# Scaling all eight heads on VectorE, with softmax shares and slot numbers in PSUM, and register loads moved up

### What does this kernel compute?

```python
alpha = e / (e_sum[dst] + 1e-10)                 # one share per edge and head
msg = h_src * alpha[:, :, None]                  # h_src: gathered rows, 8 x 64
out = jnp.zeros((n, h_, d_), x.dtype).at[dst].add(msg)
```

### Which lines change?

ScalarE's part of the loop is removed: VectorE scales all 8 heads (128x1024) in one instruction per item. Each `share` also writes the shares to PSUM, over the totals, and the scaling of the first 79 items reads them there. `places` reads the row of numbers 0 to 127 from a copy in PSUM. The 15 `value_load`s stand right behind the words' computation, early in VectorE's program, where they stood behind the first `share`, ahead of the loop.

```diff
--- before.py
+++ after.py
@@ -64,7 +64,6 @@
     BANKS = (0, 1, 2, 3, 7)
     SB = 4
     SHARES = [(0, 1), (1, 2)] + [(c, c + 2) for c in range(2, CC, 2)]
-    SHARE_AT = {CB * c0: n for n, (c0, _) in enumerate(SHARES)}
     SHARE_BY = {max(CB // 2 * c0 - 4, 0): n for n, (c0, _) in enumerate(SHARES) if n}
     FULLC = NE // P
     REST = NE - FULLC * P
@@ -77,7 +76,7 @@
     NCOL = NPAIR + NOV + 1
     LNG = [(0, 2), (2, 4), (4, 7), (7, NT)]
     ROUND = 1.5 * 2 ** 23
-    HV = H - 2
+    HV = H
     NSH = -(-NPAD // 512)
     WB = 3
     SKIP = 1 << 20
@@ -650,18 +649,6 @@
                 act.wait_ge(s("pe_p"), n + 1)
                 act.copy(p_rows[:, b0:b1, :, :], ps[:, 4 + n, 0:(b1 - b0) * P].rearrange("p (b c h) -> p b c h", b=b1 - b0, c=CC)
                          ).then_inc(s("p_raw"), 1)
-            for k in range(NCX):
-                if k in SHARE_AT:
-                    act.wait_ge(s("p_done"), SHARE_AT[k] + 1)
-                if k == NM:
-                    act.wait_ge(s("px_in"), 16 * NX)
-                act.wait_ge(landed[sem_of[k // 2]], 32 * turn_of[k // 2])
-                for h in range(HV, H):
-                    o = act.activation(slot(k)[:, h * HD:(h + 1) * HD], slot(k)[:, h * HD:(h + 1) * HD], ACT.Copy,
-                                       scale=p_c[:, k, h:h + 1])
-                if k % 2:
-                    o.then_inc(s("act_msg"), 1)
-
             def root(g):
                 act.wait_ge(s("gnn_var"), g + 1)
                 b = slice(*LNG[g])
@@ -912,7 +899,6 @@
                 if i >= len(BANKS):
                     pe.wait_ge(s("acc_done"), i - len(BANKS) + 1)
                 pe.wait_ge(s("dve_msg"), i + 1)
-                pe.wait_ge(s("act_msg"), i + 1)
                 for u in range(2):
                     k = 2 * i + u
                     o = pe.matmul(ps[:, BANKS[i % len(BANKS)], :], S[:, k % (2 * SB), :], slot(k), start=(u == 0), stop=(u == 1))
@@ -1182,6 +1168,7 @@
                 link(v.scalar_tensor_tensor(out=wword[:, :], in0=wword[:, :], scalar=16.0, in1=by_word[:, j, :], op0=ALU.mult,
                                             op1=ALU.add))
             link(v.tensor_copy(wword_i[:, :], wword[:, :]))
+            words = [v.value_load(wword_i[0:1, n:n + 1], min_val=0, max_val=1 << 24) for n in range(NWORD)]
             v.tensor_copy(srcx[:, 0:NM], ecol[:, 0, 0:NM])
             link(v.tensor_copy(hi[:, :, :], ecol[:, 0:2, :]))
             link(v.tensor_single_scalar(hi[:, :, :], hi[:, :, :], 7, op=ALU.arith_shift_right))
@@ -1296,11 +1283,11 @@
                 link(v.scalar_tensor_tensor(out=sc2, in0=lead[:, :], scalar=carried[:, 0:1], in1=sc2, op0=ALU.mult, op1=last_op))
                 link(v.scalar_tensor_tensor(out=sc2, in0=trail[:, :], scalar=carried[:, 1:2], in1=sc2, op0=ALU.mult, op1=last_op))
 
-            def places(m):
+            def places(m, numbers=iota_row[:, :]):
 
                 c0, c1 = SB * m, min(SB * m + SB, NCX)
                 v.tensor_tensor(S[:, c0 % (2 * SB):c0 % (2 * SB) + c1 - c0, :],
-                                iota_row[:, :].unsqueeze(1).to_broadcast([P, c1 - c0, P]),
+                                numbers.unsqueeze(1).to_broadcast([P, c1 - c0, P]),
                                 dloc[:, c0:c1].unsqueeze(2).to_broadcast([P, c1 - c0, P]), ALU.is_equal)
 
             over_segments(e_b, ALU.max, ALU.max, 1)
@@ -1312,7 +1299,10 @@
             v.tensor_scalar(sc2, sc2, 1e-10, None, ALU.add).then_inc(s("total_done"), 1)
             v.wait_ge(s("p_raw"), 3)
             v.wait_ge(s("pe_p"), 4)
-            totals = ps[:, 4:7, :].rearrange("p b n -> p (b n)")[:, 0:EB].rearrange("p (b c h) -> p c b h", b=CB, c=CC)
+            of_totals = ps[:, 4:7, :].rearrange("p b n -> p (b n)")
+            totals = of_totals[:, 0:EB].rearrange("p (b c h) -> p c b h", b=CB, c=CC)
+            iota_ps = of_totals[:, EB:EB + P]
+            v.tensor_copy(iota_ps, iota_row[:, :])
 
             def share(n):
 
@@ -1320,12 +1310,11 @@
                 r = sc1[:, 0:(c1 - c0) * CB * H].rearrange("p (c b h) -> p c b h", b=CB, h=H)
                 w = p_c[:, CB * c0:CB * c1, :].rearrange("p (c b) h -> p c b h", b=CB)
                 link(v.reciprocal(r, totals[:, c0:c1, :, :]))
+                v.tensor_tensor(totals[:, c0:c1, :, :], w, r, ALU.mult)
                 link(v.tensor_tensor(w, w, r, ALU.mult))
                 v.nop().then_inc(s("p_done"), 1)
 
             share(0)
-
-            words = [v.value_load(wword_i[0:1, n:n + 1], min_val=0, max_val=1 << 24) for n in range(NWORD)]
 
             def add_item(i):
 
@@ -1347,10 +1336,15 @@
                         v.wait_ge(s("ex_in"), 32 * NX)
                         dx2 = dloc[:, NM:NCX].rearrange("p (w u) -> p w u", u=2)
                         link(v.tensor_tensor(dx2, dx2, shift[:, :].unsqueeze(2).to_broadcast([P, NX, 2]), ALU.subtract))
-                    places(i // 2)
+                    places(i // 2, iota_ps)
                 v.wait_ge(landed[sem_of[i]], 32 * turn_of[i])
                 rows = slot_pair(i)[:, :, 0:HV * HD].rearrange("p u (h d) -> p u h d", d=HD)
-                v.tensor_tensor(rows, rows, p_c[:, 2 * i:2 * i + 2, 0:HV].unsqueeze(3).to_broadcast([P, 2, HV, HD]), ALU.mult
+                if i < NG:
+                    c, b = 2 * i // CB, 2 * i % CB
+                    w = totals[:, c, b:b + 2, 0:HV]
+                else:
+                    w = p_c[:, 2 * i:2 * i + 2, 0:HV]
+                v.tensor_tensor(rows, rows, w.unsqueeze(3).to_broadcast([P, 2, HV, HD]), ALU.mult
                                 ).then_inc(s("dve_msg"), 1)
                 if i >= 2:
                     add_item(i - 2)
```

### What does the profiler show before the change?

One profiled execution on the slowest core, in us unless ns is written; L12 is line 12 of the kernel. 1 busy time (PEld: TensorE's weight loads), 2 busy tenths in 40 slices (PEclk: granted clock), 3 DMA queues, 4 the chain that ended last, 5 costly groups with the idle time before them and its releaser, 6 DMA issues.

```text
span 848.9 us, 9476 instructions
## 1 busy us (share of the span) xinstructions
PE 647.6 (76%) x3122; PEld 307.6 (36%) x3122; DVE 493.1 (58%) x925; ACT 231.9 (27%) x555; POOL 305.8 (36%) x290
## 2 busy tenths in 40 slices
PE   2879996215599996674427999999999998898740
PEld 2647664212233332221116755433333333232210
DVE  2978888834699996662888485433334332222206
ACT  1345554122444433334126512110111111111100
POOL 1000002777688877777423002121121221211210
PEclk9989998556799999997565699999999999999975
DMA  8216653677568856786052102898999999999418
GB/s 238 98 31 148 190 158 97 171 194 246 162 191 271 293 168 180 208 313 204 6 222 87 38 1 82 304 388 325 359 411 406 413 414 406 407 394 389 155 44 330
DMA packets 69137, 194.02 MB, mean 229 GB/s; under 512 B 15495, under 2 KB 16625, under 8 KB 69090
## 3 DMA queue, kind: packets, MB, share of 16 engines
q1 hardware_dynamic: 37172, 99.80, 32.8%
q0 software_dynamic: 19440, 56.41, 21.5%
q10 hardware_dynamic: 12478, 37.23, 11.4%
HBM read 184.04 MB, written 16.58 MB: 236 GB/s over the span
## 4 chain that ended last, share of the span: by engine, by line
PE 55%; DVE 14%; DMA 14%; issue 9%; DVEq 2%; ACTq 1%; another core or an unknown queue 1%; POOL 1%; ACT 1%; SPq 1%; POOLq 0%
PE ps L918 16%; PE ps L1023 11%; PE ps L1036 5%; DMA arena<-in_L_ffn_W_dram 5%; PE ps L782 5%; PE ps L957 3%; PE ps L1019 3%; PE ps L854 3%; DMA edge<-in_L_ffn_W_dram 2%; PE ps L873 2%; DMA arena<-edge_keys 2%; PE ps L963 2%; DMA ring<-y_rows 2%; DVEq L1328 1%; PE ps L1071 1%
## 5 line engine op out<-in xcount | busy, mean ns | idle before, releaser
L512 POOL DMA_INDIRECT nxb<-h_rows,srcx x50 | 56.0, 1121 | 154.4 <-DMA h_rows<-ring 136.1
L1571 DVE TENSOR_TENSOR nxb<-ps,nxb 128x256 f32<-128x256 f32 (+1 forms) x33 | 14.0, 424 | 161.3 <-ACT nxb L738 100.3
L545 POOL DMA_INDIRECT y_rows<-nxb,slot_tab x32 | 33.5, 1045 | 202.8 <-ACT nxb L741 202.8
L512 POOL DMA_INDIRECT ring<-h_rows,srcx x74 | 89.7, 1212 | 22.5 <-issue 20.4
L918 PE MATMUL ps<-ring,edge 128*128 128x512 f32 x148 | 72.5, 637 | 30.6 <-issue 27.1
L1023 PE MATMUL ps<-arena,nxb 128*64 128x512 f32 x352 | 82.8, 614 | 0.0
L1337 DVE TENSOR_TENSOR xn<-ps,xn 128x512 f32 x88 | 60.3, 685 | 32.5 <-remote 20.1
L918 PE MATMUL ps<-nxb,edge 128*128 128x512 f32 x100 | 51.9, 664 | 35.0 <-DVE nxb L1353 18.1
L782 PE MATMUL ps<-ident,nxb 128*128 128x128 f32 (+1 forms) x248 | 50.3, 322 | 23.1 <-ACT nxb L685 20.1
L782 PEld LDWEIGHTS ps<-ident,nxb 128*128 128x128 f32 (+1 forms) x248 | 38.8, 206 | 71.9 <-issue 65.6
L1036 PE MATMUL ps<-arena,nxb 128*64 128x512 f32 x260 | 63.9, 604 | 0.9 <-DVE nxb L1574 0.9
(11 more groups left out here) (288 smaller groups left out, 1118.6 us busy)
## 6 DMA issues: line engine op xcount, KB each, us to landing
arena<-in_L_ffn_W_dram SPq DMA_DIRECT2D x47, 1024.0 KB
arena<-in_L_ffn_W_dram ACTq DMA_DIRECT2D x29, 1024.0 KB
edge<-in_L_ffn_W_dram SPq DMA_DIRECT2D x20, 1024.0 KB
arena<-edge_keys SPq DMA_DIRECT2D x22, 320.0 KB
ring<-y_rows SPq DMA_DIRECT2D x9, 512.0 KB, 5.5
ring<-edge_keys SPq DMA_DIRECT2D x10, 320.0 KB
h_rows<-ring SPq DMA_DIRECT2D x10, 256.0 KB, 2.4
nx_rows<-nxb SPq DMA_DIRECT2D x10, 256.0 KB, 2.0
```

Source lines behind the costliest of these rows:

```text
L512: pool.indirect_dma_start(out=slot(k), out_offset=None, in_=h_d[:, :], in_offset=bass.IndirectOffsetOnAxis(ap=srcx[:, k:k + 1], axis=0)).t ...
L545: pool.indirect_dma_start(out=y_d[:, :], out_offset=bass.IndirectOffsetOnAxis(ap=at, axis=0), in_=yo[:, u, :], in_offset=None, bounds_chec ...
```

### What were the times without the change?

| what | before |
|---|---|
| median of 3 runs | 850.09 us (843.47 to 854.05) |
| the profiled execution's time | 850.7 us |
| its span in the trace | 848.9 us |
| mean granted TensorE clock | 0.88 of full |
| busy: PE / DVE / ACT / POOL | 647.6 / 493.1 / 231.9 / 305.8 us |
| chain that ended last: PE / DVE / DMA / issue | 55% / 14% / 14% / 9% |
| stretch 180 to 405 us (225 us), busy: PE / DVE / ACT / POOL | 159.8 / 157.3 / 88.9 / 175.9 us |

### Faster or slower?

The edit cost 1.2% of the run time.

The kernel after takes 861.78 us (median of 10 runs, 856.62 to 865.79), the kernel before 853.7 us on the same occasions (10 runs). The ratio is 1.0118, with a 95% interval of 1.0075 to 1.0161: slower by 1.2%. The profiled execution after took 863.49 us, its span is 861.7 us.

What follows compares the result with a forecast made beforehand. The prediction took GpSimd's gathers to bound the loop, with VectorE waiting for them. 12 us more in the front, less 27 us for gathers and 8 us for the one-hot matrix, gave -23 us: 827 us, between 806 and 856.

Steps and rivals of the forecast that it cites:

- gathers are held by VectorE's reads of two SBUF operands: In the loop: a gather takes 0.956 us while VectorE is still, 1.12 to 1.21 us on average; PSUM operands end this.
- the ring and nxb gathers alone would give back 27 us: In the loop: 74 gathers into ring get 0.256 us shorter and 50 into nxb 0.165 us, 27 us together.
- the register loads, moved from ahead of the loop into the serial front, would put 12 us on the path: In the front: loads of 16.1 us meet 3.6 us of VectorE slack, so gathers start about 12 us later.
- VectorE's larger scaling would fit beside the rest: In the loop: scaling grows from 0.95 to about 1.27 us, 28 us over 88 items, mostly fitting into VectorE's idle time.
- 8 us come back: Behind the last gather: building a one-hot matrix beside GpSimd's adds takes 0.7 us for 9.13 us, 8 us less.
- The strongest way to the other side: Gathers are paced by descriptors or DMA, not VectorE's reads, so the front's 12 us stay alone: 862 us.

### Why was the prediction wrong?

The prediction said 827 us, between 806 and 856 us; measured were 861.78 us. The main cause: with the shares in PSUM nothing holds up GpSimd's gathers any more, they start every 1.26 us as long as a buffer is free, and TensorE's word that an item is done (a counter that it raises, on which VectorE's adds and GpSimd's next gathers wait) then comes up to several us late. VectorE's idle time ahead of its adds rose from 32.5 to 57.2 us. With only the shares read from SBUF again it fell to 5.8 us and the kernel took 845.83 us, 16 us less, 1.3% faster than the kernel before; with the shares left in PSUM but the gathers spaced to 1.5 us by small memsets, it took 851.35 us, and the waits were gone from 235 us on. The lost time shows at the loop's end: when the last gather started, VectorE had 17 items left to add and needed 37.2 us for them (before 9 items and 28.9 us, with the shares back in SBUF 4 items and 8.0 us).

- That gathers are held by VectorE's reads of two SBUF operands, and that shares in PSUM end this: right. Gathers into the buffers ring went from 1212 to 1031 ns on average, into nxb from 1121 to 970 ns, and GpSimd's gathers together from 204.1 to 175.0 us. One that started with a scaling of SBUF shares took 1.77 us before, and those beside a scaling with its shares in PSUM take 0.95 us. The Trainium skill states it in "SBUF — State Buffer", section "SBUF: two separate sides": a VectorE instruction with two SBUF inputs and a GpSimd one that reads SBUF exclude each other for their whole length. The trace agrees, if the row numbers that a gather takes from SBUF (srcx) count as such a read.
- That the ring and nxb gathers alone would give back 27 us: this step failed. It took the time of one gather, times their number, as time on the path. Gathers became 29 us shorter in all, and GpSimd's pauses between them grew by 30 us (33.2 us beyond the usual 0.3 us each, 3.4 before). So from the first gather to the last it took 260.6 us, for 259.8 us before. GpSimd ran ahead until it had no free buffer, and then stood until TensorE's word that one was free: seven pauses of 2.2 to 3.4 us end with late words, about 18 us of the 33; the longest, 12.9 us until 268.4 us, ends with a word that came on time, because TensorE was itself behind after VectorE's earlier waits. A pause between gathers was not all waste: with 1.51 us from one to the next the word came in time.
- That the register loads, moved from ahead of the loop into the serial front, would put 12 us on the path: right in kind, twice too large. The loads were taken at 16.1 us with 3.6 us of slack; in the front they took 9.5 us, and the first gather came 6.7 us later (147.4 for 140.7 us). Put back ahead of the loop, they held VectorE for at most 9.65 us there too, and the kernel took 857.69 us.
- That VectorE's larger scaling would fit beside the rest: 1.27 us was foreseen, 1.21 us measured for 0.95 us, 23 us over 88 items. It holds in this sense: with ScalarE put back for two heads and VectorE's work 23 us smaller, the kernel still took 858.42 us. The Trainium skill, in "VectorE: DVE Perf Modes", section "The TRN2 errata — SBUF-src ops pay a fixed extra latency per instruction", gives (N + 151) / 0.96 ns for a float32 `tensor_tensor` add of N elements. As an estimate from that page of the Trainium skill, 1.22 us for 1024; the traces agree, with 1.21 us for shares in PSUM and 1.23 us for shares in SBUF.
- That 8 us come back because no one-hot matrix (of target slots) takes 9.13 us beside GpSimd's adds any more: right for the matrix, none over 0.7 us is left, and with the numbers alone back in SBUF one took 10.34 us again and the kernel 871.67 us. But the stretch behind the last gather grew from 28.9 to 37.2 us all the same, for the items that were left.
- The strongest way to the other side was said to be 862 us, with gathers paced by descriptors or DMA and 12 us in the front. That time fits to a microsecond by luck, for the mechanism doesn't: the gathers did become faster, and the front costs 6.7 us.

Not settled is why the word comes late. Of the counter's raises on record in the loop, the following were over 0.1 us away from the modelled end of every item's matmuls: 25 of 64 in the kernel after, 11 of 68 before, 27 of 70 with gathers 1.35 us apart, and 5 of 80 with gathers 1.51 us apart, none of them after 235 us. With the shares back in SBUF, where gathers are held at irregular times and start 1.46 us apart on average, there were still 13 of 71, those from 293 to 313 us 1 to 3 us late, but VectorE mostly had other work meanwhile and waited only 5.8 us. So with holds the delay was shorter, and not gone. Reads of shares from PSUM by VectorE are not needed for it: the kernel before has such waits too. Whether the number of gathers or the bytes that they move count (256 KB per 1.26 us are 208 GB/s) was not tried.

### What carries over to other kernels?

A faster step pays only if something waits for it last; ask what the engine does with the time it gains, here to run ahead until it had no free buffer, with the words of another engine delayed meanwhile. When a change frees an engine that others held, compare the gap between another engine's last instruction and its consumer's first one, before and after: a gap that no instruction explains is a cost of its own. Take a change with several parts apart: here eight heads on VectorE, early register loads and numbers in PSUM together gained 1.3%, and shares in PSUM turned that into a loss of 1.2%.

### What was not expected of the hardware?

- A counter that TensorE raises behind each item was seen to rise three times within 0.12 us, 6.7 us behind the modelled end of the first of the three items, while GpSimd's gathers of 256 KB started every 1.26 us.
- The same 15 register loads held VectorE for 9.5 us early in the kernel and for 9.65 us when they were put back ahead of the loop, but for most of 16.1 us there in the kernel before, where by the trace the first eight took 5.3 us and the last seven 10.6 us. Why is open.
- TensorE lost speed on top: in the loop, from VectorE's first scaling to its last add, the granted clock was 0.85 on average after the change, 0.90 before and 0.95 with the shares in SBUF. When words came late at 294 us, TensorE had nothing to do for 5.5 us, until 296.6 us; from there on the granted clock was 0.50 (1.2 GHz), and an item's matmuls took 3.7 us, where they took 1.9 us at full clock, 2.4 GHz (us, busy time of PE, PEld, DVE, ACT and POOL, granted clock, DMA share, GB/s):

```profile
296.50:300.00 3.50, 3.41 (x4) 1.51 (x5) 3.50 (x5) 0.00 (x0) 2.85 (x3) 0.50 1.02 418
```
